# Eight-core adaLN block: front rebuilt with norm passes on GpSimd, and expert weight preparation three slot tiles later

## The chip, the cores and the metric

The kernel runs on all 8 cores of one Trainium2 chip, one batch element per core, with no exchange between them. The time is the device time of the slowest core in microseconds. A profile is one execution, recorded on its slowest core.

## The reference, cut to what is computed

```python
mod = (silu(c) @ wmod).reshape(8, 6, 1, 1024)            # sa, ca, ga, sb, cb, gb
h = layernorm(x) * (1 + ca) + sa
x = x + ga * attention(h)      # q_phi, k_phi = elu(.. @ proj) + 1; window of 7 tokens;
                               # out = (s @ v) / s.sum; then @ w_out + b_out
h = layernorm(x) * (1 + cb) + sb
x = x + gb * soft_moe(h)       # rms norms, logits of 2048 tokens x 4096 slots,
                               # softmax over tokens (dispatch), 8 blocks of slots through
                               # gelu(. @ w1) @ w2, softmax over slots (combine)
```

ga and gb are floored in size at 0.25. Per core: 2048 tokens, 1024 features, 8 heads.

## The kernel before

The program has a front block (the first norm, the attention, the residual, the second norm) and a moe block. Each engine has its own order, written out by hand; they meet in semaphores. DMAs come from two queues: SP (plain) and GpSimd (those that cast fp32 to bf16). Instructions on one engine run strictly in order, so a wait holds all that stands behind it.

**Front, first part.** GpSimd issues the casting loads in the order `proj`, ca (two halves), sa (two halves), wv (four quarters), wkT (four), then wqT. SP loads x tiles 0 to 2, constants, and after sa the further x tiles, four buffers `xr`. DVE takes the statistics of x tile i (`stats`, line 686, and `aggr`, 692), ACT makes 1/sigma (`root1`, 910 and 913), DVE normalises it to bf16 (`norm1`, 698), TensorE transposes it (`turn_n`, 497), ACT evicts (`evict_n`, 918). The value products (`values`, 508) use weights that DVE scales by 1 + ca (line 810) once the shift of the values (sa times wv, 629) has been made. In round i of 17, TensorE does values(i) and turn_n(i+2); DVE does the evictions of values(i) (816), norm1(i+3), stats(i+4). From round 6 the q and k weights are folded with `proj` (522) and scaled.

**Front, second part.** Eight q/k products (542) over the first 512 tokens, each followed by Exp on ACT (936), min on GpSimd (`phi_min`, 430), add and max on DVE (`phi`, 716). Then two gate row products (551) and 21 slot steps s. A step has up to two q/k products; scores (566), mask (754), denominators (578), z_log and z_inv on ACT (945, 951) for two parities, weighted values (589), their eviction (768); from s = 3 two halves of the output projection of tile s - 3 (604) with eviction into the residual (`project_evict`, 782). The modulation rows cb and sb come in steps 0 to 3 (`row_mod`, 551) through one buffer `ah`, reloaded by GpSimd (470). The second norm of tile t = s - 4: mean (845), a = (x - mean) * cb row (854), Square(x) on ACT (980), variance (857), Ln and Exp (994, 997), h = a * r + sb row on DVE (867), Square(h) on ACT (1005); in the next step root (984, 990), scaling on GpSimd (`to_xn`, 447), transpose (613), eviction (1013). GpSimd also adds gate times bias to each x tile (`add_gab`, 437).

**Dispatch (moe block).** 32 slot tiles i: logits (1400), copy out of PSUM (1939), spill to DRAM (1226), softmax, transposes (1412), and from i = 5 two dispatch products (1425). Meanwhile w1 and w2 are prepared in 16 chunks: two casting loads each on GpSimd (1272), four sums on DVE (1689 to 1694), store on SP (1186, 1192, 1194). `prep_step(c)` gives the slot tile at which chunk c is mixed and stored. The second gate (gb) runs on DVE at i = 3 (1818 to 1825).

The functions that the change touches follow.

## Time and profile before

| | us |
|---|---|
| median of 3 runs (1883.42 to 1908.62) | 1883.71 |
| the profiled execution, its time | 1884.74 |
| its span, first to last instruction | 1883.2 |
| front block, to the first logits product | 364.4 |
| TensorE busy, of the span | 1726.4 (92%) |
| DVE, ACT, GpSimd busy | 1106.4, 660.7, 441.9 |

How to read it: a row of a timeline has start, duration, engine, line, operation, written tile <- read tiles, shape and count, and in brackets the idle time of the engine ahead of it and what ended that wait. `SPq` rows are issues of DMAs by SP; the copy itself takes longer. All eight cores show 1874 to 1883 us and a mean granted clock of 0.98.

### The profile page before, as it was taken

How to read it: one execution, taken by the hardware profiler on the slowest of the kernel's cores; microseconds unless marked ns; L12 is line 12 of the kernel's file. 1: busy time of each engine (PE TensorE's matmuls, PEld its weight loads, DVE VectorE, ACT ScalarE, POOL GpSimd, SP SyncE). 2: the span in 40 equal slices, each digit the busy share in tenths (PEclk: the TensorE clock that was granted, in tenths of full speed). 3: DMA queues.
4: the chain of work that ended last, by engine and by line, in shares of the span. 5: the costliest groups of instructions: out<-in, count | busy, mean ns of one | idle time of the engine just before them, and what ended most of it. 6: DMA issues, size and time to landing. Idle time of an engine off the chain costs nothing.

```text
span 1883.2 us, 25302 instructions; the slowest of 8 cores (1874.2 to 1883.2 us)
## 1 busy us (share of the span) xinstructions
PE 1726.4 (92%) x8805; PEld 813.5 (43%) x8978; DVE 1106.4 (59%) x1282; ACT 660.7 (35%) x1051; POOL 441.9 (23%) x270
## 2 busy tenths in 40 slices
PE   1697887589999999999999999999999999999997
PEld 1353343234444444444444444444444444444443
DVE  1474687476666766564446443634273435599992
ACT  1242477554334434313531253025401550232230
POOL 2003455200000000000364035503470338000000
PEclk9998899789999999999999999999999999999998
DMA  9965325599999999563464446353554447697821
GB/s 170 219 147 83 85 103 149 143 247 263 249 253 258 267 244 257 207 220 122 147 219 166 164 163 220 144 170 144 209 193 151 157 171 250 182 291 238 252 90 45
DMA packets 92827, 350.72 MB, mean 186 GB/s; under 512 B 7200, under 2 KB 48544, under 8 KB 75296
## 3 DMA queue, kind: packets, MB, share of 16 engines
q1 hardware_dynamic: 73552, 265.18, 42.2%
q0 software_dynamic: 19152, 83.91, 21.1%
q8 instruction: 76, 1.25, 0.3%
q14 instruction: 47, 0.39, 0.1%
HBM read 300.85 MB, written 94.37 MB: 210 GB/s over the span
## 4 chain that ended last, share of the span: by engine, by line
PE 67%; DMA 4%; POOL 4%; DVE 2%; issue 2%; ACT 1%; DVEq 0%; SPq 0%; ACTq 0%; POOLq 0%
PE bank L1434 20%; PE bank L1525 16%; PE bank L1568 11%; PE bank L1425 9%; PE bank L1400 8%; DMA rm_rep<-slot_embeds 4%; POOL reg_h L1304 4%; PE bank L1412 1%; DVE z_sl L1794 1%; ACT reg_h L1939 1%; DVE reg_a L1666 0%; DVE m_run L1651 0%; DVEq L1656 0%; POOL reg_a L1290 0%; PE bank L1544 0%
## 5 line engine op out<-in xcount | busy, mean ns | idle before, releaser
L1400 PE MATMUL bank<-xn_fm,reg_h 128*128 128x512 bf16 x1004 | 230.0, 385 | 12.4 <-ACT reg_h L1939 8.8
L1425 PE MATMUL bank<-reg_a,xn_tm 128*128 128x512 bf16 x994 | 222.4, 379 | 2.1 <-DVE reg_s L1676 0.5
L1434 PE MATMUL bank<-xn_fm,reg_f 128*128 128x512 bf16 x880 | 198.7, 379 | 1.8 <-DVE reg_s L1676 1.0
L1400 PEld LDWEIGHTS bank<-xn_fm,reg_h 128*128 128x128 bf16 x1024 | 101.4, 99 | 135.2 <-issue 18.8
L1973 ACT ACTIVATE reg_h<-m_run 128x512 bf16<-128x512 f32 x128 | 80.1, 626 | 204.2 <-DVE m_run L1722 136.3
L1425 PEld LDWEIGHTS bank<-reg_a,xn_tm 128*128 128x128 bf16 x1024 | 98.9, 98 | 115.0 <-issue 1.5
L1644 DVE TENSOR_REDUCE nmx<-reg_h 128x1 f32<-128x2048 f32 x32 | 73.1, 2286 | 121.0 <-ACT reg_h L1939 121.0
L1434 PEld LDWEIGHTS bank<-xn_fm,reg_f 128*128 128x128 bf16 x896 | 87.5, 98 | 107.0 <-issue 1.8
L1290 POOL TENSOR_TENSOR reg_a<-xn_tm 128x2048 bf16<-128x2048 bf16 x16 | 65.1, 4069 | 279.6 <-ACT xn_tm L1973 279.6
L1733 DVE TENSOR_TENSOR m_run<-m_run,bank 128x512 f32<-128x512 f32 x64 | 44.0, 688 | 137.8 <-PE bank L1434 137.8
L1525 PE MATMUL bank<-reg_f,reg_h 128*128 128x512 bf16 x502 | 111.6, 379 | 2.4 <-POOL reg_h L1304 1.9
L1939 ACT ACTIVATE reg_h<-bank,rscale_all 128x512 f32<-128x512 f32 x128 | 82.1, 684 | 77.5 <-PE bank L1400 74.6
L1434 PE MATMUL bank<-xn_fm,reg_s 128*128 128x512 bf16 x442 | 102.3, 379 | 0.3
L1434 PE MATMUL bank<-xn_fm,reg_a 128*128 128x512 bf16 x436 | 101.6, 379 | 0.6
L1946 ACT ACTIVATE reg_e<-reg_h,nmx 128x2048 bf16<-128x2048 f32 x32 | 64.1, 2003 | 84.5 <-DVE nmx L1644 84.5
L1272 POOL DMA_DIRECT2D reg_f<-w x32 | 17.1, 543 | 312.0 <-DMA w_s<-reg_f 162.7
L1525 PEld LDWEIGHTS bank<-reg_f,reg_h 128*128 128x128 bf16 x512 | 50.0, 98 | 62.8 <-issue 2.8
L508 PE MATMUL fb<-wvo,xn_fm 128*128 128x512 bf16 x261 | 62.8, 389 | 13.6 <-DVE wvo L810 13.0
L1727 DVE TENSOR_TENSOR m_run<-m_run,bank 128x512 f32<-128x512 f32 x64 | 44.0, 688 | 52.9 <-ACT m_run L1965 52.9
L1312 POOL TENSOR_TENSOR reg_h<-reg_h 128x2048 bf16<-128x2048 bf16 x16 | 74.1, 4659 | 0.6
L1651 DVE TENSOR_TENSOR m_run<-m_run,reg_h 128x2048 f32<-128x2048 f32 x31 | 70.7, 2282 | 0.0
L1304 POOL TENSOR_TENSOR reg_h<-reg_a,reg_h 128x2048 bf16<-128x2048 bf16 x16 | 67.1, 4223 | 2.1 <-PE bank L1525 2.1
(248 smaller groups left out, 2879.7 us busy)
## 6 DMA issues: line engine op xcount, KB each, us to landing
L_sp<-reg_h SPq DMA_DIRECT2D x32, 1024.0 KB, 16.4
reg_f<-w_s SPq DMA_DIRECT2D x16, 1792.0 KB, 8.1
xr<-x SPq DMA_DIRECT2D x32, 512.0 KB, 5.0
reg_f<-w POOLq DMA_DIRECT2D x32, 512.0 KB, 15.3
reg_f<-w_s SPq DMA_DIRECT2D x8, 2048.0 KB, 9.3
xn_tm<-L_sp SPq DMA_DIRECT2D x16, 1024.0 KB, 14.6
reg_a<-L_sp SPq DMA_DIRECT2D x16, 1024.0 KB, 12.6
rm_rep<-slot_embeds SPq DMA_DIRECT2D x28, 512.0 KB, 18.7
```

Of the source, the lines that this page charges most:

```text
L1290: e.tensor_tensor(hs1[:, a:z], h21[:, a:z], h22[:, a:z], ALU.add).then_inc(mix_ok, 1)
L1304: e.tensor_tensor(h11[:, a:z], hs1[:, a:z], h11[:, a:z], ALU.subtract).then_inc(mix_ok, 1)
L1312: e.tensor_tensor(h12[:, a:z], h12[:, a:z], h11[:, a:z], ALU.subtract).then_inc(mix_ok, 1)
L1400: mm = e.matmul(bank[nb][:, 0:512], se_g[(i // 4) % 2][:, c:c + 128], xn_fm[:, j * N + nb * 512:j * N + (nb + 1) * 512], start=(j == 0), s ...
L1425: mm = e.matmul(bank[6 + n % 2][:, 0:512], xn_tm[:, nt * D + dt * 128:nt * D + (dt + 1) * 128], a_tm[q % 2][:, nt * 512:(nt + 1) * 512], s ...
L1434: mm = e.matmul(bank[bk][:, 0:512], lhs1(u, g_ % 2, pr, kk), rhs1[pr][:, kk * 512:(kk + 1) * 512], start=(first and kk == 0), stop=(kk == ...
L1525: mm = e.matmul(bank[bk][:, 0:512], lhs2[pr][:, c:c + 128], ring[u % 4][:, m * 512:(m + 1) * 512], start=(pr in (1, 2, 7) and m == 0), sto ...
L1568: mm = e.matmul(bank[2 * (i % 3) + half][:, 0:512], w_blk[b % 3][:, s * CB + ti * 128:s * CB + (ti + 1) * 128], proc_at(s, half), start=(s ...
L1644: e.tensor_reduce(nmx[:, i:i + 1], l_sb[i % 2], AX.X, ALU.max, negate=True).then_inc(nm_ok, 1)
L1651: e.tensor_tensor(m_run[:], m_run[:], l_sb[i % 2], ALU.max).then_inc(m_ok, 1)
L1939: e.activation(l_sb[i % 2][:, nb * 512:(nb + 1) * 512], bank[nb][:, 0:512], AF.Copy, scale=rscale_all[:, i:i + 1]).then_inc(l_cp, 1)
L1973: e.activation(dst[:, g_ * 512:(g_ + 1) * 512], src, AF.Gelu).then_inc(ha_ok, 1)
```

## The change

The front's loads come in the order ca, wv, sa, `proj`, wkT; the value weights get a buffer of their own, so the products start ahead of the shift. The first seven value tiles are evicted without the shift, which GpSimd adds later (`add_bias`). `norm1` moves from DVE to GpSimd. The transposes run four tiles ahead, in two PSUM banks. The constants are loaded behind x tile 8. Values and q/k products share a ring of three banks. The rows of cb and sb have four places; two are made ahead of the slot steps, two at step 3. Steps 0 to 2 take three, three and two q/k units, step 3 none. The bias goes into the projection as a product with the identity. h is made on GpSimd in two instructions (`modulate`), the roots of both norms in one Ln and one Exp. In the dispatch each chunk is mixed three slot tiles later, and chunks 0 and 1 are loaded at i = 1.

```diff
@@ GpSimd queue, front
+                def norm1(i):
+                    e.wait_ge(r1_ok, i + 1)
+                    if i >= 2:
+                        e.wait_ge(nt_mm, i - 1)
+                    e.tensor_scalar(n_bf[i % 2][:], xr[i % 4][:], mv[:, 2 * i:2 * i + 1],
+                                    r1[:, i:i + 1], ALU.subtract, ALU.mult).then_inc(n_ok, 1)
...
+                def modulate(s):
+                    t = s - 4
+                    e.wait_ge(rs_okf, s - 3)
+                    e.wait_ge(a_ok, t + 1)
...
+                    e.tensor_scalar(h_t[t % 2], a_t, rs[:, 2 * s:2 * s + 1], 1.0,
+                                    ALU.mult, ALU.mult).then_inc(ar_ok, 1)
+                    e.wait_ge(ar_ok, t + 1)
+                    e.tensor_tensor(h_t[t % 2], h_t[t % 2], sbr, ALU.add).then_inc(h_ok, 1)
...
+                for i in range(NA):
+                    if i + 4 < NT:
+                        norm1(i + 4)
+                    if i > BVI and i - BVI - 1 <= BVI:
+                        add_bias(i - BVI - 1)
...
                 for s in range(NS):
+                    units = qk_at(s)
+                    if 0 <= s - 4 < NT:
+                        square_mean(s - 4)
+                    if units:
+                        phi_min(*units[0])
                     if s >= 5:
-                        to_xn(s - 5)
+                        to_xn(s)
+                    for b, u in units[1:]:
+                        phi_min(b, u)
+                    if 0 <= s - 4 < NT:
+                        modulate(s)
@@ TensorE, front
+                turn_n(2)
+                turn_n(3)
                 e.wait_ge(proj_in, 16)
                 for i in range(NA):
                     values(i)
-                    if i + 2 < NT:
-                        turn_n(i + 2)
+                    if i + 4 < NT:
+                        turn_n(i + 4)
+                    if i == BVI - 1:
+                        col_mod(sa_w, sa_in, fb[6])
+                    if i == BVI:
+                        e.wait_ge(sa_ok, 1)
+                        value_shift(0)
+                        value_shift(1)
@@ project
+                    e.matmul(bk[:, 0:512], ident_bf[:], gab[:, half * 512:half * 512 + 512],
+                             start=True, stop=False)
@@ DVE, front (stats now holds aggr)
                 for i in range(NA):
+                    if i == BVI + 1:
+                        e.wait_ge(g_ev, G_NO[("bv", 1)] + 1)
                     for half in range(2):
...
+                        value_evict(i, half)
-                    if i + 3 < NT:
-                        norm1(i + 3)
                     if i + 4 < NT:
                         stats(i + 4)
-                        aggr(i + 4)
@@ ACT, slot steps
+                    if s >= 4:
...
+                        e.activation(lq[:, a:z], vq[:, a:z], AF.Ln).then_inc(lq_ok, 1)
+                        e.wait_ge(lq_ok, s - 3)
+                        e.activation(rs[:, a:z], lq[:, a:z], AF.Exp, scale=-0.5
+                                     ).then_inc(rs_okf, 1)
+                    for b, u in units[1:]:
+                        phi_exp(b, u)
                     if 1 <= s <= NA:
                         z_log(s - 1, 0)
+                        z_inv(s - 1, 0)
                     if 0 <= t1 < NT:
                         e.wait_ge(h_ok, t1 + 1)
                         e.activation(trash[:], h_t[t1 % 2], AF.Square, scale=1.0 / 32,
                                      accum_out=qh[:, t1:t1 + 1]).then_inc(sqh_ok, 1)
                     if 1 <= s <= NA:
-                        z_inv(s - 1, 0)
                         z_log(s - 1, 1)
                         z_inv(s - 1, 1)
@@ dispatch
         def prep_step(c):
-            return 2 + (17 * c) // 10
+            return 5 + (17 * c) // 10
@@ GpSimd, dispatch
-                load_prep(0)
-                load_prep(1)
                 nxt = 2
                 for i in range(SC):
                     e.wait_ge(l_mm, 4 * i + 4)
...
+                    if i == 1:
+                        load_prep(0)
+                        load_prep(1)
```

## Rows read from the trace of the kernel before

**Rows 1.** Timeline: TensorE at the start and end of the values.
```profile
66.11 5.88 PE L508 MATMUL fb<-wvo,xn_fm 128*128 128x512 bf16 x16 [13.02 <-DVE wvo L810]
...
139.88 13.97 PE L542 MATMUL fb<-xn_fm,reg_h 128*128 128x512 bf16 x62 [1.05 <-DVE v_last L816]
```

**Rows 2.** DMA issues at 3.8, 6, 8.1 and 38.5 us: count, KB, us to landing.
```profile
reg_h<-wmod POOLq DMA_DIRECT2D x1, 1024.0 KB, 34.6
...
wvo<-wv POOLq DMA_DIRECT2D x1, 512.0 KB, 45.2
...
gab<-b_out SPq DMA_DIRECT2D x1, 512.0 KB, 48.3
...
xr<-x SPq DMA_DIRECT2D x1, 512.0 KB, 22.3
```

**Rows 3.** Timeline: one round of the values stage (start, us, engine, line).
```profile
76.17 3.62 PE L508 MATMUL fb<-wvo,xn_fm 128*128 128x512 bf16 x16
...
77.33 1.28 DVE L686 BATCH_NORM_STATS2 bst<-xr 128x6 f32<-128x512 f32 x2
...
79.40 0.20 ACT L913 ACTIVATE r<-lnv 128x1 f32<-128x1 f32 x1
...
79.90 0.69 DVE L816 TENSOR_TENSOR xn_tm<-fb,bvga 128x512 bf16<-128x512 f32 x1 [0.40 <-PE fb L508]
80.07 3.62 PE L508 MATMUL fb<-wvo,xn_fm 128*128 128x512 bf16 x15
...
80.51 0.80 DVE L698 TENSOR_SCALAR n_bf<-xr,mv,r 128x1024 bf16<-128x1024 f32 x1
```

**Rows 4.** Timeline: the row products behind their three waits.
```profile
176.58 3.54 PE L551 MATMUL fb<-ah,silu_rep 128*128 128x512 bf16 x8 [9.10 <-DMA ah<-wmod]
...
191.06 3.57 PE L551 MATMUL fb<-ah,silu_rep 128*128 128x512 bf16 x8 [5.58 <-DMA ah<-wmod]
...
204.98 2.81 PE L551 MATMUL fb<-ah,silu_rep 128*128 128x512 bf16 x7 [4.38 <-DMA ah<-wmod]
```

**Rows 5.** Timeline: one slot step without q/k work, mean to mean.
```profile
325.75 0.21 DVE L845 TENSOR_SCALAR m<-psum 128x1 f32<-128x1 f32 x1
...
327.13 0.29 ACT L990 ACTIVATE xs<-lx,l_col 128x1 f32<-128x1 f32 x1
...
327.60 1.12 POOL L447 TENSOR_SCALAR xn_tm<-ah,xs 128x1024 bf16<-128x1024 f32 x1 [4.11 <-ACT xs L990]
...
328.42 1.36 DVE L867 SCALAR_TENSOR_TENSOR ah<-ah,r,sbr 128x1024 f32<-128x1024 f32 x1 [0.92 <-ACT r L997]
328.68 3.32 POOL L437 TENSOR_TENSOR xr<-xr,gab 128x1024 f32<-128x1024 f32 x1
...
329.14 1.89 PE L604 MATMUL fb<-wvo,reg_h 128*128 128x512 bf16 x8
...
330.94 0.59 ACT L951 ACTIVATE rz_f<-rz_f 128x488 f32<-128x488 f32 x1
...
334.26 0.21 DVE L845 TENSOR_SCALAR m<-psum 128x1 f32<-128x1 f32 x1
```

**Rows 6.** Line 845's means (median ns, first and last start); GpSimd's add alone.
```profile
L845 DVE TENSOR_SCALAR m<-psum x16: 214/214/215, 213.7 to 347.8; 128x1 f32<-128x1 f32 x16
...
191.18 2.33 POOL L437 TENSOR_TENSOR xr<-xr,gab 128x1024 f32<-128x1024 f32 x1
```

**Rows 7.** Timeline: TensorE's scores in two neighbouring steps with q/k work.
```profile
273.29 0.39 PE L566 MATMUL fb<-qphi,kphi 64*128 64x122 bf16 x8
...
283.16 0.39 PE L566 MATMUL fb<-qphi,kphi 64*128 64x122 bf16 x8
```

**Rows 8.** Waits of TensorE, 364 to 960 us (total, times, longest); stage table.
```profile
PE bank L1400 <- ACT reg_h L1939: 8.8, 2, 6.6
...
PE bank L1412 <- DVE reg_e L1657: 2.5, 2, 1.4
...
780.00:800.00 20.00, 19.89 (x116) 10.06 (x117) 9.22 (x9) 6.56 (x9) 0.00 (x0) 1.00 0.29 119
```

More of the change, by code:

```diff
@@ L82 @@
 X_NO = _x_order()
+E_NO = _e_order()
+E_KEY = {n: k for k, n in E_NO.items()}
 def _counts(keys):
@@ L287, in build @@
         at_v = attn.rearrange("p (k n) -> p k n", n=1024)
-        bt1 = fb[4][:, 0:512].bitcast(BF16)
+        bt1 = [fb[3 + i][:, 0:512].bitcast(BF16) for i in range(2)]
         bt2 = fb[3][:, 0:512].bitcast(BF16)
@@ L402, in _ @@
             def _(e):
-                e.dma_start(proj_bf[:], dr["proj"][:]).then_inc(proj_in, 16)
                 for h in range(2):
@@ L415, in _, with to_xn @@
+                def to_xn(s):
+                    t = s - 5
+                    e.wait_ge(rs_okf, s - 3)
+                    e.tensor_scalar(v_at(t, 0, D), h_t[t % 2], rs[:, 2 * s + 1:2 * s + 2],
+                                    2.0 ** 20, ALU.mult, ALU.mult).then_inc(xn_ok, 1)
+                for i in range(4):
+                    norm1(i)
                 e.wait_ge(col_mm, 1)
@@ L790, in _ @@
                               ).then_inc(srep_ok, 1)
-                aggr(0)
-                stats(1)
-                aggr(1)
-                norm1(0)
-                norm1(1)
+                for i in range(1, 4):
+                    stats(i)
                 e.wait_ge(col_mm, 1)
                 e.tensor_scalar(oneca[:], fb[5][:, 0:8], 1.0, None, ALU.add).then_inc(ca_ok, 1)
-                stats(2)
-                aggr(2)
-                norm1(2)
-                e.wait_ge(col_mm, 2)
@@ L828, in _ @@
+                    if i == BVI:
+                        for half in range(2):
+                            shift_evict(half)
+                    if i > FOLD0:
+                        scale_wqk(2 * (i - FOLD0) - 2)
+                        scale_wqk(2 * (i - FOLD0) - 1)
+                scale_wqk(14)
+                scale_wqk(15)
                 e.wait_ge(bias_mm, 16)
@@ L838, in _ @@
                 gate(1)
+                for k in range(2):
+                    cs_evict(k)
                 e.wait_ge(gg_ok, 2)
```

477 lines of the change are left out of this document (243 added, 234 removed).

## Prediction

> **What bounds the kernel now.** I read the table of stages first. From about 420 us on TensorE is busy nearly all the time (19.89 of 20 us in the stretch shown in [rows 8]); its idle time lies in the front (0 to 364 us) and in the first tiles of the dispatch. So the question is when the front ends, and it is answered by chains of waits, not by busy shares.
>
> The front has three parts. (a) TensorE waits for weights until the value products start at 66.1; they run to 138.8, where the first q/k product waits for the last value eviction [rows 1]. The reader should see that the values wait for DVE's scaling of the weights, which stands on DVE behind the statistics of x tile 3, landed at 38.5 + 22.3 = 60.8 [rows 2]. (b) From 138.8 to the first mean of the second norm (line 845, at 213.7 [rows 6]) come eight q/k products, the gate rows and slot steps 0 to 3, with three waits for `ah<-wmod` of 9.10, 5.58 and 4.38 us: one buffer serves four loads, so each load is late [rows 4]. (c) The slot steps: a step without q/k work takes 334.26 - 325.75 = 8.51 us, and it is a closed ring over DVE, ACT and back [rows 5]; one with q/k work takes 9.87 us (283.16 - 273.29) [rows 7]. In (c) no engine is full; latency sets the period. That is what the new front touches twice.
>
> **Start of the values.** The weight loads are one queue and land in order: the second half of the shift weights (sa) at 3.8 + 34.6 = 38.4, the last quarter of wv at 6 + 45.2 = 51.2 [rows 2]. The change swaps sa and wv, so wv lands at about 38 and sa where wv's end was. It also puts `proj` behind sa, and TensorE still waits for `proj_in` ahead of values(0). So the start is not wv's 38 but the end of the same eight loads, 51.2, plus what x tiles 3 to 7 now take beside them in place of the constants: I take 55, bounds 51 and 60. That is 11 us earlier than 66.1.
>
> **The values stage: a new wait in each tile.** Before, a tile's period is 3.90 us (matmuls from 76.17 to 80.07), TensorE transposes tile i+2 behind values(i), and DVE normed that tile one round earlier, so nobody waits [rows 3]. After, TensorE's order is values(i), turn_n(i+4), values(i+1). turn_n(i+4) needs norm1(i+4) on GpSimd, that needs root1 on ACT, that needs stats(i+4), and on DVE stats(i+4) stands behind value_evict(i,1), which needs the end of values(i). Queued behind the waiting transposes are values(i+1), whose inputs have long been ready. The look-ahead of four is void: the chain starts only when values(i) is done. Its length by [rows 3] and [rows 5]: matmul end 79.79 (76.17 + 3.62) to eviction 79.90 is 0.11; eviction to the next DVE instruction 0.61 (80.51); statistics to the end of Exp 77.33 to 79.60, 2.27; ACT to GpSimd 0.18 (Exp's end at 327.42, next start 327.60); the norm on GpSimd, by the nearest form (1024 fp32 to bf16, two scalars) 1.12; to TensorE about 0.2. Sum 4.5 us. A gap of that size also costs clock: behind gaps of 4.38, 5.58 and 9.10 us eight matmuls took 2.81, 3.57 and 3.54 us [rows 4] instead of 1.89 [rows 5], so the granted clock was partly or wholly at 1.2 GHz. That is +0.9 to +1.7 per tile; bounds 0 and 3.4 (both halves of a tile at the 3.57 rate); I take 1.4. It hits i = 0 to 11: 12 x (4.5 + 1.4) = 70.8 us. The value shift (16 matmuls, 3.5) and the second column product (1) move into the stage, 4.5. End of the values: 55 + 72.7 (the old stage, 138.8 - 66.1) + 70.8 + 4.5 = 203, against 138.8: **+64**. The x loads and wk, wq are in time then: with all queues full, x tile 3 landed 4.4 us behind the constant ahead of it (60.8 and 8.1 + 48.3 = 56.4 [rows 2]), less than half the new period. The constants' own packets are slow as well (the last of seven took until 56.4), and behind x tile 8 on SP they would stall x tile 9 if a tile took 4 us; at 10 us they are hidden.
>
> **Rows, gate, steps 0 to 3.** Loads of the rows into four places remove the three waits, 19.1 us, and with them the slow restarts, some 4 us. The eight q/k units of steps 0 to 3 are now in steps 0 to 2, three per step, and DVE has three phi, a mask, two folds and an eviction there: some 3 us given back. The output weights still load after the last value product. **-20**, bounds -24 and -12.
>
> **The slot steps: two instructions on GpSimd inside the ring.** The old ring [rows 5]: mean at 325.75, a and Square, variance, Ln, Exp; `h` on DVE from 328.42 for 1.36; Square(h) on ACT behind it; then z_inv(.,0) (0.59), z_log and z_inv of the other parity, the eviction behind it, and project_evict(.,1), whose end starts the next mean at 334.26. In the new kernel h is `modulate` on GpSimd: a scale (1.12 by the form above), then an add of two fp32 tiles, 2.33 to 3.32 [rows 5, 6]. It stands behind to_xn (1.12) on GpSimd, which waits for the same Exp. ACT waits for it in Square(h), and behind that stand z_log and z_inv of parity 1, so it is still in the ring; only z_inv(.,0) leaves it. Change per step: 1.12 + 1.12 + 2.33 + 0.1 - 1.36 - 0.59 = +2.7, so 8.5 becomes 11.2. Merging Ln and Exp of the two norms saves ACT 0.5 us, not on the ring. In steps with two q/k units one more phi_min (0.6) stands ahead: about 11.9 against 9.87, +2.1. Eight steps (4 to 11) and six (12 to 17): 8 x 2.1 + 6 x 2.7 = **+33**. The bias add that left GpSimd costs TensorE two 512-column matmuls a step, hidden by TensorE's slack. The last tile pays the same way once more with no overlap: 1.12 + 1.12 + 2.33 - 1.36 = **+3**.
>
> The add's price lies between 2.33 (DVE on other work) and 3.32, with DVE's `h` beside it from 328.42 [rows 5]. The Trainium skill, SBUF — State Buffer, section "Who interferes with whom", says that a DVE instruction with two SBUF inputs contends with a GpSimd instruction that reads SBUF, and that whoever is first holds the shared pair for the whole instruction. By that rule the trace agrees, (3.32 beside `h`), and since `h` leaves DVE, the add should cost 2.33. I take 2.33 because in that part of the step DVE has only work that reads PSUM; 3.32 stays as the bound, 14 us more in the sum.
>
> **The dispatch.** TensorE waits there for 8.8 us at line 1400 and 2.5 at line 1412 [rows 8]. At tile 3 the gate's eight operations stand on DVE ahead of floor_ssq, which the roots and so tile 4's copy need; they stay there, so most of the 6.6 us stays. Prep loads 0 and 1 are issued a step later but stand behind `gb_w` on the queue either way. What goes is the stores and loads of preps 0 to 2 between 400 and 450, so the waits of 2.5 at line 1412: **-2**, bounds -13 (all of them and their slow restarts) and +5. The last store moves from tile 27 to tile 30; the first weight unit is needed at 862, and 780 to 800 the DMA share is 0.29 [rows 8], so it is covered.
>
> **Sum.** +64 - 20 + 33 + 3 - 2 = +78. The profiled execution took 1884.74 us (its span is 1883.2), 1.0 above the median of 1883.71, so 1884.7 + 78 = 1962.7; I say 1962.
>
> **Rivals.**
> Only the values gap is real, and the ring of the slot steps has slack that I miss (ACT can reach z_log earlier): +78 - 33, so 1930. Against it: my sum of the old ring closes on 8.51 us to 0.1. Chance 0.08.
> Only the ring is real, the gap in the values is not: +78 - 71, then the constants in SP's queue delay x tile 9 by some us: 1892 to 1900. For it: x tiles are loaded four ahead. Against it: the order on DVE is fixed, statistics behind eviction. Chance 0.06.
> The other side: both chains are hidden. Values 11 us earlier, +4.5 for the moved products, rows -20, dispatch -2: 1884.7 - 28.5 = 1856. It decides if GpSimd's norm could start before values(i) ends, which is where a look-ahead of four would pay; with the dispatch waits at their bound it is 1845. Chance 0.06.
> Slower still: the whole values stage runs at 1.2 GHz (matmuls 0.43 instead of 0.22) and the add takes 3.32: 12 x 2.0 (the bound of 3.4 in place of 1.4) and 14 more, 2000. For it: TensorE is busy only half the period. Chance 0.08.
> A rule that speaks against the move by itself: the Trainium skill, GPSIMD Engine Reference, section "Engine selection", has two-input elementwise work at about half VectorE's speed and one-input work near line rate. Here the add is 2.33 against 1.36 for DVE's `h` of the same size [rows 5, 6], as it says; the one-input form is 1.12 against 0.80 on DVE [rows 3, 5]. At 0.80 the values gap would be 0.3 shorter, 4 us in all.
>
> **How the numbers follow.** My forecast, both chains real, 0.72; its own range 1935 to 1990 (restarts 0 to 2 per tile are -17 and +7, start -4 and +5, rows -4 and +8, dispatch -11 and +7, taken together not all at once). The first and last rivals touch it, so 1920 to 2004 holds about 8 in 10. A measurement of this kernel tells about 2% from no change, that is 1846 and 1921. Faster than that: half of the third rival, 0.03. Within: its other half, the second, and a tail of mine, 0.12. Slower 0.85.
>
> **What would show it.** Step by step: first value matmul near 55 behind `proj`; TensorE idle about 4.5 us ahead of each `turn_n` for twelve tiles, released by POOL, and a granted clock under 1 there; last value near 203; no wait for `wmod` rows; line of the mean 16 times with 11 to 12 us between; ACT idle ahead of Square(h), released by POOL; the dispatch's wait at tile 4 still there. If turn_n shows no wait, +64 is wrong and so is the sign. If the values start at 40, proj did not queue behind sa.

## The result: 1.088 times the time, 96 us above the forecast

| | before | after |
|---|---|---|
| median | 1883.93 | 2058.14 |
| ratio, 95% interval | | 1.0881 (1.0771 to 1.0992) |
| profiled execution, its time | 1884.74 | 2057.5 |
| its span | 1883.2 | 2056.0 |
| TensorE busy, of the span | 92% | 89% |
| DVE, ACT, GpSimd busy | 1106.4, 660.7, 441.9 | 1082.7, 659.7, 525.1 |

The ratio is that of the means of the executions used, 1889.97 and 2056.52; one execution of before took 1908.62 and lifts its mean by 6 us. The direction was forecast, the size was not. The loss by the steps of the prediction, each from the profiled executions:

| step | forecast | measured |
|---|---|---|
| start of the values | 66.1 to 55: -11 | 54.2: -12 |
| values, start to end of the last product | 72.7 to 148: +75 | 198.1: +125 |
| from there to the first mean | -20 | 74.9 to 65.2: -10 |
| first to last of the 16 means | +33 | 134.1 to 173.8: +40 |
| last mean to the first logits product | +3 | 16.6 to 20.8: +4 |
| dispatch to the end | -2 | 1518.8 to 1544.0: +25 |
| sum | +78 | +173 |

Start with the page of the changed kernel: busy shares of TensorE, its granted clock, and the two groups that name the largest loss (line, engine, tiles, shapes, count, then busy us, mean ns, and the idle time ahead with what ended it).

```profile
PE 1828.9 (89%) x9010; PEld 845.8 (41%) x9010; DVE 1082.7 (53%) x1253; ACT 659.7 (32%) x1019; POOL 525.1 (26%) x324
PE   1545699864899999999999999999999999999997
...
PEclk9777777886978899999999999999999999999999
...
L566 PE MATMUL fb<-ident_bf_s,n_bf 128*128 128x128 bf16 x128 | 16.0, 307 | 122.4 <-POOL n_bf L448 122.4
...
L448 POOL TENSOR_SCALAR n_bf<-xr,mv,r 128x1024 bf16<-128x1024 f32 x16 | 61.1, 3821 | 145.1 <-ACT r L997 145.1
```

TensorE is idle about half the time in the second to fourth slices (51 us each), and 122.4 us of idle time stand ahead of the transposes (`turn_n`), released by the norm on GpSimd. The longest of these waits, 22.9 us, is that of the first transpose at the start of the kernel, where a version with the norm on DVE waits as long (23.0, below); some 100 us belong to the later tiles. The norm takes 3821 ns. I had priced it at 1.12 us. GpSimd is itself idle for 145.1 us ahead of those norms: it is slow and late, not full.

One round of the values stage shows the chain; it answers to [rows 3].

```profile
82.32 1.01 PE L566 MATMUL fb<-ident_bf_s,n_bf 128*128 128x128 bf16 x8 [7.25 <-POOL n_bf L448]
83.13 5.75 PE L584 MATMUL fb<-wvs,xn_fm 128*128 128x512 bf16 x16
...
88.98 0.69 DVE L780 CAST xn_tm<-fb 128x512 bf16<-128x512 f32 x1 [1.44 <-PE fb L584]
89.59 1.28 DVE L769 BATCH_NORM_STATS2 bst<-xr 128x6 f32<-128x512 f32 x2
...
91.66 0.20 ACT L997 ACTIVATE r<-lnv 128x1 f32<-128x1 f32 x1
92.10 3.78 POOL L448 TENSOR_SCALAR n_bf<-xr,mv,r 128x1024 bf16<-128x1024 f32 x1 [10.03 <-ACT r L997]
96.13 1.01 PE L566 MATMUL fb<-ident_bf_s,n_bf 128*128 128x128 bf16 x8 [7.25 <-POOL n_bf L448]
```

The order is the forecast one: eviction of values(i), statistics, root, norm, transposes, and only then values(i+1). The gap is 7.25 us, the sixteen value products take 5.75 instead of 3.62, the eight transposes 1.01 instead of 0.61, and a round lasts 13.8 us where it lasted 3.90.

A slot step without q/k work, mean to mean, answers to [rows 5].

```profile
438.67 0.21 DVE L931 TENSOR_SCALAR m<-psum 128x1 f32<-128x1 f32 x1
...
440.87 0.20 ACT L1075 ACTIVATE rs<-lq 128x2 f32<-128x2 f32 x1
...
441.25 1.12 POOL L494 TENSOR_SCALAR xn_tm<-ah,rs 128x1024 bf16<-128x1024 f32 x1 [2.02 <-ACT rs L1075]
...
442.45 1.12 POOL L486 TENSOR_SCALAR ah<-ah,rs 128x1024 f32<-128x1024 f32 x1
...
443.72 2.34 POOL L489 TENSOR_TENSOR ah<-ah,csr 128x1024 f32<-128x1024 f32 x1
446.16 1.06 ACT L1084 ACTIVATE n_bf<-ah 128x1024 bf16<-128x1024 f32 x1 [3.78 <-POOL ah L489]
...
447.95 0.61 ACT L1035 ACTIVATE rz_f<-rz_f 128x488 f32<-128x488 f32 x1
...
450.05 0.21 DVE L931 TENSOR_SCALAR m<-psum 128x1 f32<-128x1 f32 x1
```

450.05 - 438.67 = 11.38 us against 8.51. ACT stands idle for 3.78 us ahead of Square(h), released by the add on GpSimd, and the denominators of parity 1 come after it. A low clock of TensorE does not make this stage long: core 4, whose granted clock from 320 to 400 us was 0.83 to 0.91 where that of core 3 was 0.76 to 0.85, took 175.7 us for the 16 means, core 3 173.8.

Last, the dispatch. The stage table of two cores of the same execution (after each stretch: length, busy time and count of TensorE, its weight loads, DVE, ACT and GpSimd, then granted clock, DMA share, GB/s). Core 3 ended last, core 4 first.

```profile
core 3: us, PE busy (x) PEld busy (x) DVE busy (x) ACT busy (x) POOL busy (x), PEclk, DMA share, GB/s
...
580.00:600.00 20.00, 20.00 (x90) 8.88 (x88) 12.55 (x15) 6.77 (x9) 1.05 (x2) 0.81 0.57 205
...
700.00:720.00 20.00, 20.00 (x90) 8.88 (x88) 7.92 (x8) 6.57 (x9) 1.05 (x2) 0.81 1.02 254
```

```profile
core 4: us, PE busy (x) PEld busy (x) DVE busy (x) ACT busy (x) POOL busy (x), PEclk, DMA share, GB/s
580.00:600.00 20.00, 20.00 (x118) 10.02 (x116) 14.18 (x21) 7.26 (x10) 1.58 (x3) 1.00 1.02 281
...
700.00:720.00 20.00, 20.00 (x118) 10.01 (x117) 14.03 (x20) 8.25 (x10) 1.59 (x3) 1.00 0.99 273
```

TensorE is full in both, but core 3 issues 90 matmuls in 20 us and core 4 issues 118 (106 in other stretches of 20 us). The granted clock is 0.81 on core 3 for some 150 us, and 150 x 0.19 = 28 us. The span of core 4 is 2020.7, and from its first logits product at 504.2 to the end it took 1516.5, 2 us less than the kernel before. So the 25 us "in the dispatch" are a clock, not a wait. The eight cores' spans run from 2020.7 to 2056.0 for this reason. (That stretch is part of the numbers below; executions in which a whole die ran at a low clock for most of their time are left out.)

### The profile page after: what moved, and what is told of

Same layout as the page of the kernel before. It is cut to its first block, busy times and chain, and to the rows that moved or that the text cites. A ratio compares the mean times of both kernels' runs of the same rounds, so it can differ in the third digit from the quotient of the medians.

```text
span 2056.0 us, 25582 instructions; the slowest of 8 cores (2020.7 to 2056.0 us)
## 1 busy us (share of the span) xinstructions
PE 1828.9 (89%) x9010; PEld 845.8 (41%) x9010; DVE 1082.7 (53%) x1253; ACT 659.7 (32%) x1019; POOL 525.1 (26%) x324
## 4 chain that ended last, share of the span: by engine, by line
PE 67%; POOL 4%; DMA 2%; DVE 1%; issue 1%; ACT 0%; DVEq 0%; SPq 0%; POOLq 0%; ACTq 0%
PE bank L1513 19%; PE bank L1604 15%; PE bank L1504 11%; PE bank L1479 10%; PE bank L1647 10%; POOL reg_h L1382 3%; DMA rm_rep<-slot_embeds 1%; PE bank L1491 1%; DVE z_sl L1873 1%; DMA L_sp<-reg_h 1%; ACT reg_h L2018 0%; POOL reg_a L1368 0%; PE bank L1623 0%; PE bank L1657 0%; POOL xn_fm L1396 0%
## 5 line engine op out<-in xcount | busy, mean ns | idle before, releaser
L1479 PE MATMUL bank<-xn_fm,reg_h 128*128 128x512 bf16 x1024 | 245.7, 402 | 11.4 <-ACT reg_h L2018 9.3
L1504 PE MATMUL bank<-reg_a,xn_tm 128*128 128x512 bf16 x1024 | 238.1, 393 | 0.5 <-DVE reg_s L1755 0.5
L1479 PEld LDWEIGHTS bank<-xn_fm,reg_h 128*128 128x128 bf16 x1024 | 104.7, 102 | 146.3 <-issue 63.0
L2052 ACT ACTIVATE reg_h<-m_run 128x512 bf16<-128x512 f32 x128 | 80.1, 626 | 204.1 <-DVE m_run L1801 136.2
L566 PE MATMUL fb<-ident_bf_s,n_bf 128*128 128x128 bf16 x128 | 16.0, 307 | 122.4 <-POOL n_bf L448 122.4
L1812 DVE TENSOR_TENSOR m_run<-m_run,bank 128x512 f32<-128x512 f32 x64 | 44.0, 687 | 137.7 <-PE bank L1513 137.7
L584 PE MATMUL fb<-wvs,xn_fm 128*128 128x512 bf16 x272 | 87.7, 494 | 14.2 <-DMA proj_bf<-proj 14.2
L448 POOL TENSOR_SCALAR n_bf<-xr,mv,r 128x1024 bf16<-128x1024 f32 x16 | 61.1, 3821 | 145.1 <-ACT r L997 145.1
L690 PE MATMUL fb<-wvs,reg_h 128*128 128x512 bf16 x256 | 75.5, 449 | 0.0
## 6 DMA issues: line engine op xcount, KB each, us to landing
L_sp<-reg_h SPq DMA_DIRECT2D x32, 1024.0 KB, 13.3
```

The source lines that it names most:

```text
L584: mm = e.matmul(bk[:, 0:512], xn_fm[:, c:c + 128], wvs[:, j * D + half * 512:j * D + half * 512 + 512], start=(j == 0), stop=(j == DJ - 1))
L690: mm = e.matmul(bk[:, 0:512], attn[:, c:c + 128], wo[:, h * D + half * 512:h * D + half * 512 + 512], start=False, stop=(h == H - 1))
L1479: mm = e.matmul(bank[nb][:, 0:512], se_g[(i // 4) % 2][:, c:c + 128], xn_fm[:, j * N + nb * 512:j * N + (nb + 1) * 512], start=(j == 0), s ...
L1504: mm = e.matmul(bank[6 + n % 2][:, 0:512], xn_tm[:, nt * D + dt * 128:nt * D + (dt + 1) * 128], a_tm[q % 2][:, nt * 512:(nt + 1) * 512], s ...
L2052: e.activation(dst[:, g_ * 512:(g_ + 1) * 512], src, AF.Gelu).then_inc(ha_ok, 1)
```

## The experiments

Unless a base is named, each kernel is the changed one with one edit. "First mean" is the start of the first instruction of line 931 (of before: 845), "16 means" the time from the first to the last.

**The price of the norm on GpSimd: four forms.** The form changes with the tile.

```diff
-                    e.tensor_scalar(n_bf[i % 2][:], xr[i % 4][:], mv[..], r1[..], ALU.subtract, ALU.mult)
+                    i % 4 == 0: (x, m, r,   subtract, mult)
+                    i % 4 == 1: (x, r, 1.0, mult, mult)
+                    i % 4 == 2: (x, m, 1.0, subtract, mult)
+                    i % 4 == 3: (x, r, r,   mult, mult)
```

> The changed kernel with the norm on GpSimd in four forms by tile, so that one run gives their prices: i%4 = 0 subtract a column, multiply by a column (as it is); 1 multiply by a column, multiply by 1.0; 2 subtract a column, multiply by 1.0; 3 multiply by a column twice. Forms 1 to 3 leave a part of the norm out or change it. Before, my price of 1.12 us came from form 1 on another line; the changed kernel shows 3.77 for form 0. Theory 'second column operand': forms 0 and 3 take 3.8, forms 1 and 2 take 1.1. Rival 'subtract': forms 0 and 2 take 3.8, 1 and 3 take 1.1. The total falls by 8 to 9 rounds (of twelve) times about 3 us, to about 2030, if half or more of the tiles are cheap.

Groups of GpSimd's instructions by form, 0 to 260 us:

```profile
L450 POOL TENSOR_SCALAR n_bf<-xr,mv,r 128x1024 bf16<-128x1024 f32 x4 | 15.1, 3770 | 41.6 <-ACT r L1004 41.6
L454 POOL TENSOR_SCALAR n_bf<-xr,mv 128x1024 bf16<-128x1024 f32 x4 | 14.8, 3700 | 38.3 <-ACT r L1004 38.3
L456 POOL TENSOR_SCALAR n_bf<-xr,r 128x1024 bf16<-128x1024 f32 x4 | 5.4, 1362 | 33.2 <-ACT r L1004 31.8 <-PE fb L573 1.4
L452 POOL TENSOR_SCALAR n_bf<-xr,r 128x1024 bf16<-128x1024 f32 x4 | 4.5, 1113 | 32.9 <-ACT r L1004 32.9
```

The rival holds, the subtraction costs and not the second column: 3.70 us with one column and a subtraction, 1.11 with one column and none, 1.19 with two columns and none (three of its four instances; one of 1.89 lifts the mean to 1.36). The time was 2009 to 2030 us. My 1.12 came from `to_xn`, which only multiplies.

**The same norm as multiply and add.** A column -mean/sigma is made by a small instruction, then x times r plus that column.

```diff
+                    e.tensor_scalar(nmr[:, i:i + 1], mv[..], r1[..], -1.0, ALU.mult, ALU.mult)
+                    e.tensor_scalar(n_bf[i % 2][:], xr[i % 4][:], r1[..], nmr[..], ALU.mult, ALU.add)
```

> The changed kernel with GpSimd's norm written as x times r plus a column (-mean times r, made by a small instruction ahead of it), the same result. Theory A (the subtraction makes the instruction slow, 3.77 us; multiplying by two columns took 1.36): the norm takes 1.3 to 1.5 us, the wait ahead of each turn_n falls from 7.25 to about 5.0, the round from 13.7 to 11.4, first mean from 317 to about 287, median near 2025. Theory B (any second operation that is not a multiplication, or two different ones, is slow): the norm stays near 3.7 us and the time near 2055.

```profile
98.94 0.27 POOL L450 TENSOR_SCALAR nmr<-mv,r 128x1 f32<-128x1 f32 x1 [10.31 <-ACT r L1002]
99.38 1.19 POOL L453 TENSOR_SCALAR n_bf<-xr,r,nmr 128x1024 bf16<-128x1024 f32 x1 [0.18 <-POOL nmr L450]
100.82 1.01 PE L571 MATMUL fb<-ident_bf_s,n_bf 128*128 128x128 bf16 x8 [5.10 <-POOL n_bf L453]
```

1.19 us; the gap is 5.10 with the 0.4 us of the extra small instruction in it, 4.7 without, beside the 4.5 of the forecast. First mean 279.1 instead of 317.4, 2020.3 us (ratio 1.0677, 1.051 to 1.0843).

**The look-ahead: statistics ahead of the evictions.**

```diff
                 for i in range(NA):
+                    if i + 4 < NT:
+                        stats(i + 4)
                     for half in range(2):
                         value_evict(i, half)
-                    if i + 4 < NT:
-                        stats(i + 4)
```

> The changed kernel (profiled 2057.5 us) with one swap on VectorE: in round i the statistics of tile i+4 come ahead of the two value evictions of tile i. Nothing else moves; the norm on GpSimd still takes 3.77 us. Theory 'in-order ring': the wait of 7.25 us ahead of each turn_n exists because the statistics stand behind the evictions. With the swap the chain (about 7.3 us) starts a round earlier and the wait becomes 7.3 less the round it now overlaps: a wait of 1.7 to 2.5 us, a round of about 6 instead of 13.7, values ending near 165 instead of 252, total about 85 us less: 1970 to 1980. Rival 'price': GpSimd's 3.77 us norm is what sets the round wherever the statistics stand; then the round stays above 10 us and the total above 2020. Rival 'constants': with short rounds x tile 9 stands behind seven constants on SP's queue; then one wait of 10 to 25 us on x appears near tile 9.

1987.1 us (1.0541, 1.051 to 1.0571). Cores without a stretch at 0.81 in the dispatch took 1954 to 1961. Rounds last about 6.5 us, with waits of 0.7 to 4.4: the chain that began at the end of values(i) begins earlier, as the step said. The excess over my range is the wait that the third theory named, TensorE idle for 17.47 us at 91 to 108 us. DVE stands in statistics there, and what it waits for is x tile 9:

```profile
102.12 1.29 DVE L769 BATCH_NORM_STATS2 bst<-xr 128x6 f32<-128x512 f32 x2 [14.91 <-DMA xr<-x]
```

**The norm back on VectorE,** in its old place of the order (norm1(i+3) ahead of the statistics, transposes two ahead).

```diff
@@ GpSimd
-                for i in range(4):
-                    norm1(i)
...
-                    if i + 4 < NT:
-                        norm1(i + 4)
@@ DVE
+                    if i + 3 < NT:
+                        norm1(i + 3)
                     if i + 4 < NT:
                         stats(i + 4)
@@ TensorE
-                    if i + 4 < NT:
-                        turn_n(i + 4)
+                    if i + 2 < NT:
+                        turn_n(i + 2)
```

> The changed kernel with its first part's norm put back: norm1 on VectorE in the order of the kernel before (eviction of i, norm of i+3, statistics of i+4), transposes two tiles ahead. Loads, value shift, slot steps and dispatch stay as changed. Theory 'in-order ring and price': rounds of about 4 to 4.6 us, the values start at 54 and end at 130 to 140 (plus a wait at x tile 9, if the constants on SP's queue stall it: up to 25 us), total about 1945 to 1965, that is the 40 us of the slot steps and some of the dispatch remain. If the granted clock of 0.81 at 240 to 400 and 577 to 725 us came from the values stage, it is gone and the total is nearer 1920; if it is of its own, the dispatch still shows 0.81.

```profile
L555 PE MATMUL fb<-ident_bf_s,n_bf 128*128 128x128 bf16 x128 | 10.4, 230 | 23.0 <-DMA ident_bf_s<-ident_bf 23.0
...
L931 DVE TENSOR_SCALAR m<-psum x16: 201/214/215, 214.3 to 390.6; 128x1 f32<-128x1 f32 x16
```

(The second line is that of the tile `psum`: shortest, median and longest of the 16, first and last start.) No wait of a transpose on a norm is left. One of 19.7 us at 86 to 105 us has come in its place, ahead of the products of the value shift (line 581): DVE stands at x tile 9 until 102.2. The first mean falls by 103 us, from 317.4 to 214.3, with that wait in it. 1958.0 us (1.0387, 1.0356 to 1.0417), with cores without a dispatch stretch at 1925 to 1931.

**h back on VectorE,** one instruction ahead of the second phi.

```diff
@@ GpSimd
-                    if 0 <= s - 4 < NT:
-                        modulate(s)
@@ DVE
+                        e.scalar_tensor_tensor(h_t[t1 % 2], a_t, rs[:, 2 * s:2 * s + 1], sbr,
+                                               ALU.mult, ALU.add).then_inc(h_ok, 1)
```

> The changed kernel with h back on VectorE as one instruction, in its old place between the two phi; values stage as changed. Theory 'ring of the slot steps': periods of the mean fall from 12.1 and 11.4 to 9.9 and 8.2 us, the stretch from first to last mean from 173.8 to 132 to 138, total 36 to 42 us less, about 2018. Rival 'clock': the longer periods came mostly from TensorE at a granted 0.81; then they fall by less than 1 us each and the total by less than 15.

```profile
L929 DVE TENSOR_SCALAR m<-psum x16: 203/214/215, 311.3 to 447.5; 128x1 f32<-128x1 f32 x16
```

136.2 us for the 16 means instead of 173.8, the old 134.1 but for 2. The two executions took 2011.8 and 2024.5 us, cores without a dispatch stretch 1976 to 1982.

**Which ring: Square(h) behind both parities of the denominators.**

```diff
+                    if 1 <= s <= NA:
+                        z_log(s - 1, 1)
+                        z_inv(s - 1, 1)
                     if 0 <= t1 < NT:
                         e.wait_ge(h_ok, t1 + 1)
                         e.activation(trash[:], h_t[t1 % 2], AF.Square, ..)
-                    if 1 <= s <= NA:
-                        z_log(s - 1, 1)
-                        z_inv(s - 1, 1)
```

> The changed kernel with ACT's Square(h) behind the logarithm and exponential of both parities of the denominators instead of between them. Theory A (the ring of a slot step is mean, roots, GpSimd's min, scaling and two-instruction h of 3.5 us, Square(h), z of parity 1, weighted values, mean): with Square(h) out of that ring a step without q/k work falls from 11.4 to 9.5 to 9.9 us, one with it from 12.1 to about 10.5, 16 means over 148 to 156 instead of 174, total 18 to 26 less than the changed kernel. Theory B (GpSimd's own work in a step, or h's double buffer, is the bound): 16 means over 170 or more, no gain over 5 us.

```profile
L931 DVE TENSOR_SCALAR m<-psum x16: 201/214/214, 318.1 to 464.4; 128x1 f32<-128x1 f32 x16
```

146.3 us, 27.5 less, with GpSimd's load unchanged. So most of what h on GpSimd costs comes from ACT meeting it in mid-step, not from GpSimd being full. 2027.6 us (1.0766, 1.0715 to 1.0816) beside 2058.5 for the changed kernel on the same chip.

**The preparation shift, with the changed front.** The changed kernel again, and the same with `return 2 + (17 * c) // 10` and the two loads ahead of the loop; they ran on one chip. An earlier run of the second, on another chip, follows.

> The changed kernel itself, once more, beside the same kernel with the preparation shift undone. In the first measurement six of eight cores of the profiled execution had a stretch of the dispatch at a granted clock of 0.81 and took 2048 to 2056 us, two had none and took 2021 to 2023. Theory A (the stretch belongs to the chip and the moment): this kernel and the one without the shift have it equally often; where neither has it both take 2021 to 2031. Theory B (the shift, or the shifted kernel's front, brings it): this one 2050 to 2058, the one without the shift near 2025 on the same chip.

> The changed kernel with only the preparation shift undone, on the same chip as the changed kernel. Theory A: as the changed kernel within 5 us, with or without the stretch. Theory B: 25 to 30 us less than the changed kernel.

> The changed kernel with only the preparation shift undone. Theory A (shift brings the 0.81 stretch of the dispatch, which most cores of the changed kernel had): most cores near 2020 as the two that had none, the median near 2025. Theory B (the stretch is independent of the shift): 2050 to 2058 as the changed kernel, some cores at 2020.

With the shift 2055.4 to 2058.9 in four executions, without it 2032.2 to 2034.1 in four: 25 us between the medians. Of the 32 cores of four executions 20 took 2047.7 to 2057.3 with the shift, none over 2034 without. The stretch is not bound to the shift, though: in a fifth execution without it, whose die 0 ran at 0.80 to 0.81 on the mean, two cores of die 1 took 2055 and 2056. The same core (5) in both, at the same time:

```profile
560.00:580.00 20.00, 19.77 (x87) 8.81 (x88) 15.08 (x16) 10.41 (x16) 0.00 (x0) 0.80 0.48 161
580.00:600.00 20.00, 20.00 (x90) 8.88 (x88) 12.56 (x21) 6.57 (x9) 1.06 (x2) 0.81 0.81 214
```

```profile
560.00:580.00 20.00, 14.28 (x68) 6.53 (x69) 14.14 (x17) 9.63 (x16) 1.06 (x2) 0.83 1.02 284
580.00:600.00 20.00, 19.45 (x103) 9.19 (x102) 8.95 (x13) 5.55 (x8) 1.05 (x2) 1.00 1.03 225
```

Both kernels have the wait at slot tile 4 just before, 6.6 and 6.4 us (line 1479, of the kernel without the shift 1478). Behind it the clock of the second goes back to 1.00, that of the first stays at 0.81. The DMA share is 0.48 with the shift and 1.02 without, but it does not decide by itself; core 3 of the same execution with the shift has it as low and gets its clock back:

```profile
560.00:580.00 20.00, 20.00 (x96) 9.08 (x95) 16.77 (x18) 9.76 (x14) 0.00 (x0) 0.89 0.48 159
580.00:600.00 20.00, 20.00 (x118) 10.09 (x117) 13.50 (x22) 7.97 (x11) 1.58 (x3) 1.00 0.98 235
```

On the other chip the kernel without the shift took 2028.7 and 2032.8. The changed kernel was not measured there, and no kernel with the shift that was (two, below) showed a stretch of the dispatch on it, so that run does not tell the two theories apart.

**The preparation shift alone, with the front of before.** Measured on two chips, one after the other.

> The front of before, untouched; only the dispatch half of the change (each chunk mixed three slot tiles later, chunks 0 and 1 loaded at i = 1). Theory A, the 25 us that the dispatch lost are the clock's and come from how the front ends: the same as before within 3 us, no stretch of the dispatch at a granted clock of 0.81. Theory B, the shift of the preparation itself brings that stretch: about 1884 + 30 = 1914 us, with 0.81 in windows between 400 and 560 us. My prediction's step was -2 us (bounds -11 and +7).

> The front of before with the preparation shift alone, measured again on whatever chip this call gets, since on the first chip every execution of it had cores with a dispatch stretch at 0.81 and so had some executions of the kernel before. Theory A (the shift alone costs nothing where the clock stays at 1.00): cores without the stretch at 1875 to 1882 as before. Theory B (the shift makes the stretch likelier): most executions near 1908 beside 1884 of before.

On the second chip 1884.5 beside 1886.5, ratio 0.9988 (0.9978 to 0.9999): the -2 us of the forecast, a difference barely clear of the noise. On the first chip three executions at 1908.7, 1909.7 and 1913.2, with a 0.81 stretch on 4 to 6 cores each; the cores without one took 1875 to 1881. The kernel before took 1881.6, 1883.9 and 1886.3 there, and in one execution 1906.5, by the same stretch on two cores. So the stretch needs neither the new front nor the shift, but on that chip too it came more often with the shift (14 of 24 cores, against 2 of 32).

**Both GpSimd moves undone, `proj` loaded first.**

```diff
@@ on top of norm and h on VectorE; GpSimd queue
+                e.dma_start(proj_bf[:], dr["proj"][:]).then_inc(proj_in, 16)
                 for h in range(2):
                     e.dma_start(ca_w[:, h * 4096:(h + 1) * 4096], ..)
```

> The changed kernel with the norm and h back on VectorE and proj loaded first: the rest of the front's rebuilding (early values, four places for rows, one ring of three banks, one Ln and Exp for both roots, bias as a product) alone. From the runs with one of them back: first mean 214.3 with proj behind sa, so 200 if the values start at 40 instead of 54, 214 if another load then holds them; 16 means over 136; the rest 1535 with the clock at 1.00 in the dispatch, 1565 with a stretch at 0.81. Theory A (the two moves to GpSimd are all of the front's loss): 1871 to 1885 with the clock at 1.00, 1901 to 1915 if a core shows the 0.81 stretch. Theory B (something else in the rebuilt front also costs): above 1915.

1912.3 and 1917.0, with the two cores without a dispatch stretch at 1882.5 and 1883.4. That is 138 us below such cores of the changed kernel (2020.7), and what the two moves gave alone, 103 in the first mean and 38 in the 16 means, adds up to 141. First mean 226.5, above both numbers that I had put down. TensorE idles for 26.33 us at 78 to 104, DVE too:

```profile
101.72 1.28 DVE L754 BATCH_NORM_STATS2 bst<-xr 128x6 f32<-128x512 f32 x2 [26.71 <-DMA xr<-x]
```

That is x tile 9 behind the seven constants, and their transfers are slow for their size (KB, us to landing, 0 to 130 us):

```profile
ah<-b_out SPq DMA_DIRECT2D x1, 512.0 KB, 39.7
mask_s<-mask SPq DMA_DIRECT2D x1, 183.0 KB, 18.3
ident_f_s<-ident_f SPq DMA_DIRECT2D x1, 64.0 KB, 31.9
ones_f_s<-ones_f SPq DMA_DIRECT2D x1, 64.0 KB, 37.6
```

**The best form of the norm on GpSimd, constants left in place.** Multiply and add, statistics first, `proj` first, h on VectorE.

> The norm on GpSimd as multiply and add, with the statistics of tile i + 4 ahead of the evictions, proj loaded first, h on VectorE. Theory A (GpSimd can carry the norm if its form is cheap and its input comes early): no wait of over 1 us ahead of turn_n except at x tile 9, where the constants stand ahead in SP's queue (17.5 us when the statistics went first alone), first mean near 215, 16 means over 136, total 1886 with the clock at 1.00 in the dispatch, 1916 with a 0.81 stretch. Theory B (GpSimd's norm stays a link of the chain whatever its price): first mean above 240, total above 1911 even at clock 1.00.

1925.5 and 1927.8 (1.0182, 1.0022 to 1.0341, too wide to call), a third at 1931.2; cores without a dispatch stretch at 1893 to 1899, above the 1886 expected. First mean 225.2. The wait at x tile 9 is 26.24 us here as well, the others are 0.2 to 2.1 but for one of 14.07 at the second round. My estimate had left the tile-9 wait at 17.5 although the rounds had become shorter.

**The constants behind x tile 13.**

```diff
@@ on top of norm and h on VectorE, proj first; SP
-                    if n == 8:
+                    if n == 13:
```

> The kernel with norm and h back on VectorE and proj first, and the constants moved in SP's queue from behind x tile 8 to behind x tile 13. In the run without that, TensorE waited 26.3 us for x tile 9, which stood behind the seven constants. Theory A (the constants' place is the wait): no wait of over 3 us at x tile 9, first mean 200 to 205 instead of 226, total 1860 to 1867 with the clock at 1.00 in the dispatch, 1887 to 1895 with a 0.81 stretch there. Theory B (the queues of casting loads starve the x tiles at that time whatever stands in SP's queue): a wait of 10 us or more stays, first mean above 213.

> The same with the preparation of the expert weights as before (chunk c at slot tile 2 + 1.7 c, chunks 0 and 1 loaded at once). Theory A (the shift makes the dispatch's 0.81 stretch likelier: it was there in four of eight cores with the front untouched): the stretch is rarer than in the run with the shift, the cores without it at the same 1860 to 1867. Theory B (the stretch comes by chance of the chip and the moment): as often as with the shift. The wait ahead of the dispatch's transposes (line 1412 of before, 2.5 us) may come back.

```profile
L929 DVE TENSOR_SCALAR m<-psum x16: 204/214/216, 196.5 to 332.6; 128x1 f32<-128x1 f32 x16
```

The first of them: 1868.1 us, 0.9901 (0.9878 to 0.9925). The wait at x tile 9 is 2.60; one of 8.08 us came further on, at 105 to 113, where DVE waits for x tile 14, which now stands behind the constants. The second, with the preparation as before: 1870.8, 0.9913 (0.9892 to 0.9934). No core of either showed a stretch of the dispatch on this chip, and at full clock the shift is worth 2.7 us here. These two take 1% less than the kernel before; the intervals exclude no change, though 1% is less than the 2% at which I call a kernel faster. A repetition on a third chip:

> The version of 1868 us (norm and h on VectorE, proj first, constants behind x tile 13, preparation shifted), beside the same with the preparation as before. On one chip the changed kernel showed the dispatch's 0.81 stretch on 20 of 32 cores of its undisturbed executions and on none with the shift undone. Theory A (the shift brings the stretch, whatever the front): on a chip where it can come, 1890 to 1897 here. Theory B (it needs the changed kernel's front): 1868 here too.

> The same without the preparation shift. Theory A: 1866 to 1872 in most executions, 15 to 28 us less than the version with the shift on the same chip. Theory B: as the version with the shift within 3 us.

Without the shift seven executions at 1867.8 to 1873.9, two at 1893 and one at 1898.8 (0.9913, 0.9847 to 0.9979 without the last), each of these three with one pair of cores above the rest. With it one at 1867.3 and one at 1905.9, with two such pairs; in two more, die 1 took 2024 to 2165 and the four cores of die 0 1862.5 to 1866.8. Too few to say whether this front, too, gets the stretch more often with the shift.

**The norm on GpSimd against the norm on VectorE, all else at its best.** Multiply and add, statistics first, `proj` first, h on VectorE, constants behind x tile 13.

> The best version so far (1868 us: norm and h on VectorE, proj first, constants behind x tile 13) with the norm on GpSimd again, but as multiply and add, and the statistics ahead of the evictions. Theory A (GpSimd's norm in the cheap form is hidden once the statistics come first): the value rounds take 4.5 to 5.5 us, first mean 196 to 206, total 1866 to 1878 with the clock at 1.00 in the dispatch. Theory B (it still stands in the chain of every round): first mean above 210, total above 1880.

First mean 205.4, cores without a stretch 1869 to 1876, the median of two executions 1904.6 (1.0113, 1.0083 to 1.0142) since two and six cores had one. Against 1862 to 1867 for the cores of the same kernel with the norm on VectorE, on another chip, that is 5 to 10 us more; the first means, 205.4 and 196.5, differ by 9. What is left ahead of the transposes: 13.5 us at the second round (the first tiles' norms wait for their data, and now the products wait for them) and 0.2 to 2.4 in the others.

## Why the prediction was wrong, and where it was right

**Right: the mechanism of the values stage, and the start.** The values began at 54.15 behind `proj`, as the step on the weight queue had it (55). TensorE idles ahead of every `turn_n`, released by GpSimd, and statistics put ahead of the evictions, or the norm put back on VectorE, take that idle time away. "The look-ahead of four is void" is what the runs show.

**The step that failed first: "the norm on GpSimd, by the nearest form (1024 fp32 to bf16, two scalars) 1.12".** It took 3.77 to 3.82 us. 4.5 - 1.12 + 3.77 = 7.15, and the gap measured is 7.25. Twelve rounds of 2.75 are 33 us. By itself that would have given 1995, still inside the wider range of 1920 to 2004; the next largest part of the miss is the clock in the dispatch, below. The row that I took was near by shape and types and not by its operation; it multiplies, the norm subtracts. Nothing in the trace of before showed a subtraction on GpSimd, so a bound from the other side was due, and I gave none: the range held the price at one value. In the multiply-and-add form (1.19) the gap came out 0.2 above my number.

**The restart: 1.4 us per tile taken, about 2.3 measured.** In the round shown it is 2.5 (5.75 - 3.62 for the products, 1.01 - 0.61 for the transposes); over the twelve rounds it is 28 us, in one of them paid by the products of the value shift, which took 6.03 us. 12 x 0.9 = 11 us. It was inside my bound of 3.4. The granted clock was 0.61 to 0.80 in every 20 us from 60 to 240 us; with the 1.19 us norm and a gap of 5.1 the products still took 4.5 to 6.2 us, 5.2 on the mean against 5.5 (leaving out in both the round in which the value shift comes first). Both together are 44 of the 50 us by which the end of the values was missed.

**Rows, gate, steps 0 to 3: -20 forecast, -10 measured.** The three waits for `ah<-wmod` are gone. On core 4, without a 0.81 stretch at 240 to 320 us, the same part took 59.6 (307.6 - 248.0), so -15; on core 3, with one, 65.2. Of the missing 10 us 5.6 are the difference between these cores, which goes with the clock; the other 5 I put down to the fuller steps 0 to 2, priced at 3, which no run isolates.

**The ring of the slot steps: +33 forecast, +40 measured.** Steps without q/k work took 11.4 (forecast 11.2), with it 12.0 (11.9), but two of the eight long ones took 12.6 and 13.3; the eight together are 4 us over the forecast. I had counted fourteen intervals of the fifteen: the last took 7.3 where the old one took 5.4 (347.8 - 342.4), 2 us that my sum left out. Putting h back gives 37.6 of the 39.8; taking Square(h) out of the way gives 27.5. The add cost 2.34, the lower bound, which I took, and the tail +4 for +3.

**The dispatch: -2 forecast, +25 measured.** On the profiled core the wait at line 1491 went as forecast and the wait at slot tile 4 stayed as forecast. At full clock the shift is worth its -2 (0.9988). But with the changed front a stretch of 150 us at a granted clock of 0.81 came with it: 25 us on one chip. This is the second step that failed: no step of mine had a term for it; "TensorE has slack" and "the loads are covered" say nothing of a clock. What is shown is that the stretch is far more frequent with the shift on that chip, and that it begins behind a 6 us wait; why the clock comes back in one kernel and not in the other is open. With the shift the DMA share was 0.48 and 0.81 on core 5 against 1.02, but a core of the same execution with 0.48 kept its clock, so it is not the cause by itself.

**The sum of the parts.** Putting back norm (103), h (38) and preparation (25), each measured alone and in its own stage, takes 166 of the 173 us; with the first two together, cores at full clock in the dispatch fell by 138 of the 141. The rest of the rebuilding, the early values, four row places and the common ring of banks, gave nothing as it stood: 214.3 for the first mean with the norm on VectorE, 213.7 before. Two further edits together freed 18 us of it (196.5): `proj` first and the constants later. `proj` first alone did not (226.5). The rival "the constants in SP's queue delay x tile 9" was dismissed for a slow stage, rightly for the changed kernel; it came true as soon as the stage was fast, at 17 and 26 us rather than "some us".

**On the two rules weighed.** The rule of the Trainium skill, SBUF — State Buffer, section "Who interferes with whom", is borne out once more, from the other side. With h back on VectorE beside GpSimd's `to_xn`:

```profile
400.52 1.12 POOL L494 TENSOR_SCALAR xn_tm<-ah,rs 128x1024 bf16<-128x1024 f32 x1 [1.97 <-ACT rs L1082]
400.60 2.11 DVE L956 SCALAR_TENSOR_TENSOR ah<-ah,rs,csr 128x1024 f32<-128x1024 f32 x1 [0.90 <-ACT rs L1082]
```

h takes 2.11 instead of 1.36, and GpSimd had begun 0.08 us earlier. Read the ends: h ends 1.07 us after `to_xn` (402.71 and 401.64), and in the kernel before it was 1.06 (329.78 and 328.72 in [rows 5]). So `to_xn` held up the h of 1.36 too, but there it had begun 0.82 us ahead and was nearly through. The other rule of the Trainium skill, GPSIMD Engine Reference, section "Engine selection" (one-input work near line rate), holds here for multiplications, 1.11 to 1.19 us, and for multiply and add, 1.19, against 0.80 for the norm on DVE [rows 3]; for a subtraction the measurement decides, 3.70 to 3.82.

## What to carry to other kernels

Price a moved instruction by its operation, not by its shape: before a norm goes to GpSimd, rewrite (x - m) r as x r + (-m r), which made it three times faster here. A look-ahead helps only if its first link stands ahead of the work that it is to hide behind; follow the producer's chain to the engine's written order, and if that order puts it last, the look-ahead is zero. And when a stage gets faster, ask again what every transfer in its queue costs: the constants were free at 13.8 us a tile and cost 26 us at 4.

## What the runs showed of the hardware

- GpSimd's tensor_scalar on 128x1024 fp32 to bf16: 3.70 to 3.82 us with a subtraction, 1.11 to 1.19 with one or two multiplications, 1.19 with a multiplication and an addition. Single instances beside other work took up to 1.89.
- A granted clock of 0.81 that lasts about 150 us while TensorE is full (90 matmuls in 20 us instead of 106 to 118), then ends by itself. It began in the dispatch behind a wait of 6.3 to 6.9 us, and in the changed kernel on some cores also at 240 us. Cores 0 and 1, 2 and 3, 4 and 5, 6 and 7 had it together (2050.2 and 2048.2, 2020.7 and 2023.0 in the changed kernel). The one in the dispatch costs 25 to 30 us, the one at 240 us some 8 (2056.0 against 2048.4), and the slowest core sets the time. The Trainium skill, TensorE: Matmul & The Clock Gate, Part 1, names a peak-current limiter that takes a whole die to 13/16 of the clock once three of its cores run dense matmuls, and holds it there while the load lasts. The level agrees (0.81); here pairs of cores of one die differ, and it ends under the same load, so by these runs the two need not be the same thing.
- Small constants are slow: a 64 KB transfer landed 31.9 us after its issue, with four others ahead of it and the casting loads beside it.
